# A 32-batch transformer layer: one order of steps per engine, two pieces of work placed on other engines

**Profile.** The page is one execution under the profiler, slowest core; times in us unless marked ns, Lnnn a source line. Parts: engine busy times, 40 slices in busy tenths (PEclk is TensorE's granted clock), DMA queues, the critical chain, the costliest instruction groups (busy, mean ns, idle before and its releaser), DMA issues. The chain is left out here.

```text
span 2428.3 us, 57742 instructions
## 1 busy us (share of the span) xinstructions
PE 2162.9 (89%) x19280; PEld 1652.3 (68%) x19370; DVE 2030.8 (84%) x8045; ACT 1647.4 (68%) x4609; POOL 1500.9 (62%) x1614
## 2 busy tenths in 40 slices
PE   4689999999999999999999999999999999999864
PEld 3566767677777767777776777777677777767642
DVE  4778788888888888888888888888888898888864
ACT  2366677776677777767777776777776677777642
POOL 2346566666766666666666666666666666666543
PEclk9899999999999999999999999999999999999986
DMA  3110010101110010111001001110100110010100
GB/s 99 61 30 25 19 36 25 34 25 28 34 34 25 26 34 25 28 34 34 25 26 34 25 27 34 34 25 26 34 25 27 34 34 25 26 34 23 29 14 9
DMA packets 85395, 74.62 MB, mean 31 GB/s; under 512 B 18544, under 2 KB 79344, under 8 KB 85104
## 3 DMA queue, kind: packets, MB, share of 16 engines
q1 hardware_dynamic: 85104, 70.93, 10.6%
HBM read 45.72 MB, written 8.39 MB: 22 GB/s over the span
## 5 line engine op out<-in xcount | busy, mean ns | idle before, releaser
L1152 ACT ACTIVATE prob<-prob,nmax 128x256 f32<-128x256 f32 x1024 | 508.5, 500 | 215.7 <-DVE nmax L879 215.5
L1240 POOL TENSOR_TENSOR prob<-prob,precs 128x512 f32<-128x512 f32 x512 | 524.0, 1042 | 200.3 <-DVE precs L886 197.8
L879 DVE CUSTOM_DVE_ANT_0 prob<-bank,alibi 128x256 f32<-128x256 f32 x1024 | 372.2, 420 | 51.7 <-PE bank L579 51.0
L475 PE MATMUL bank<-ident,prob 128*128 128x128 f32 x2048 | 315.8, 277 | 18.7 <-ACT pT L1159 13.9
L1159 ACT COPY pT<-bank 128x512 f32<-128x512 f32 x512 | 299.8, 586 | 40.0 <-PE bank L475 39.9
L1176 ACT ACTIVATE px<-px,nmx 128x128 f32<-128x128 f32 x1024 | 313.5, 391 | 19.1 <-DVE nmx L988 17.0
L475 PEld LDWEIGHTS bank<-ident,prob 128*128 128x128 f32 x2048 | 236.4, 141 | 81.5 <-issue 39.9
L598 PE MATMUL bank<-pT,v_sb 128*64 128x256 f32 x2048 | 252.0, 388 | 5.9 <-DVE xtok L899 5.2
L988 DVE CUSTOM_DVE_ANT_0 px<-bank,mask 128x128 f32<-128x128 f32 x1024 | 225.9, 286 | 20.0 <-PE bank L658 11.2
L487 PE MATMUL bank<-w_hi,x_hi 128*128 128x256 f32 (+1 forms) x512 | 193.3, 377 | 50.8 <-DVE by_sin L860 26.8
L1305 POOL TENSOR_SCALAR hq<-hh 128x1024 bf16<-128x1024 f32 x64 | 233.1, 3642 | 5.6
(11 more groups left out here) (209 smaller groups left out, 6042.6 us busy)
## 6 DMA issues: line engine op xcount, KB each, us to landing
raw<-in_xT SPq DMA_DIRECT2D x32, 256.0 KB, 2.7
kx_tok<-in_ctx SPq DMA_DIRECT2D x32, 256.0 KB, 3.0
xtok<-in_x SPq DMA_DIRECT2D x32, 256.0 KB, 2.8
raw<-in_ctxT SPq DMA_DIRECT2D x32, 256.0 KB, 3.4
kx<-k_sin SPq DMA_DIRECT2D x256, 32.0 KB, 2.0
vs<-vx SPq DMA_DIRECT2D x64, 128.0 KB, 2.3
out_y<-x SPq DMA_DIRECT2D x32, 256.0 KB, 2.1
cellk<-in_cell SPq DMA_DIRECT2D x32, 64.0 KB, 3.6
```

Of the source, the lines that this page charges most:

```text
L475: last = nc.tensor.transpose(bank[:, n * P:(n + 1) * P], src, ident[:])
L879: v.tensor_tensor_reduce(out=prob[:, (2 * p + q) % SLOTS, c, :], in0=psum[SCORES[c]][:, q * L:(q + 1) * L], in1=alibi[:, p % 2, :], scale= ...
L1152: nc.scalar.activation(prob[:, (2 * p + q) % SLOTS, c, :], prob[:, (2 * p + q) % SLOTS, c, :], ACT.Exp, bias=nmax[:, i:i + 1], scale=-1.0, ...
L1240: g.tensor_tensor(prob[:, n % SLOTS, :, :], prob[:, n % SLOTS, :, :], precs[:, 2 * n:2 * n + 2].unsqueeze(2).to_broadcast([P, 2, L]), ALU. ...
```

**Old kernel.**

- time before, median of 3 runs: 2421.6 us
- the profiled execution, its span: 2430.4 us, 2428.3 us
- TensorE matmul busy: 2162.9 us (89%), 19280 instructions
- TensorE weight loads busy: 1652.3 us (68%)
- VectorE busy: 2030.8 us (84%), 8045 instructions
- ScalarE busy: 1647.4 us (68%), 4609 instructions
- GpSimd busy: 1500.9 us (62%), 1614 instructions
- DMA engines: 31 GB/s on the mean, busy 11%
- granted TensorE clock, mean: 0.975 of full

**Computes.**

```python
# 1: self-attention, 16 query heads over 4 key heads of width 64
q = rope(x @ Wq); k = rope(x @ Wk); v = x @ Wv      # rope(q) = q * cos + rotate_half(q) * sin
attn = softmax(q @ k.T / sqrt(64) + slopes * (key - query))
x = layernorm(x + (attn @ v) @ Wo)
# 2: cross-attention, 16 heads of width 16; windows of 64 see themselves and the one before;
#    causal, and only where the cells of query and key are equal
q, k, v = rotary(proj(ln(x), Wq)), rotary(proj(ln(ctx), Wk)), proj(ln(ctx), Wv)
x = layernorm(x + proj(ln(softmax(where(mask, q @ k.T / 4, MIN)) @ v), Wo))
# 3: feed-forward, inner width 1024
def act_quant(x):
    scale = 127 / clip(max(abs(x), axis=-1), 1e-5)
    return clip(round(x * scale), -128, 127) / scale
bitlinear = lambda x, w: act_quant(x) @ weight_quant(w)
x = layernorm(x + bitlinear(silu(bitlinear(x, Wg)) * bitlinear(x, Wu), Wd))
```

**Patch.** Each engine gets a list of its own for head, body and tail; an engine without part in a step no longer has it in its list. Semaphores start at zero; a wait that needs nothing is a wait for a semaphore that GpSimd raises first. HC goes from GpSimd to VectorE. In step Q, ScalarE copies the projection from PSUM to qtok, GpSimd multiplies that by the cosines in place and then adds the sines' product, and VectorE makes the sines' product alone, once the copy is made. ScalarE makes one exponential at the start. The steps' other work is what it was.

```diff
@@ -27,7 +27,6 @@
-CREDIT = 2
 SLOTS = 4
 
 
@@ -41,7 +40,7 @@
 COUNT = dict(
     xT_loaded=16, xtok_loaded=16, ctx_loaded=16, ctxT_loaded=16, cell_loaded=64, kx_filled=128, vs_loaded=32, stored=16,
 
-    x_hi=1, x_lo=1, proj_mm=5, V_mm=1, rot_prod=10, rot_sum=5, v_ready=1, kT_mm=1, k_hi=1, k_ready=1, qT_mm=4, q_hi=4, q_ready=4,
+    x_hi=1, x_lo=1, proj_mm=5, V_mm=1, rot_prod=6, rot_sum=5, q_raw=4, q_cos=4, v_ready=1, kT_mm=1, k_hi=1, k_ready=1, qT_mm=4, q_hi=4, q_ready=4,
     S_mm=8, s_neg=32, p_exp=32, p_recip=16, p_norm=16, T_mm=16, pT_ready=16, O_mm=4, oT_hi=4, oT_ready=4, W_mm=2, y_half=1, y_ready=1,
 
     y_st=2, y_mv=2, y_eps=3, y_rstd=1, x1_norm=1, x1_ready=1, NX_mm=1, yT_hi=1, yT_ready=1, QX_mm=1, qx_prod=1, qx_rot=1, QXT_mm=1, qxT_ready=1,
@@ -64,110 +63,253 @@
-BODY = [
-    (2, 'R', 12), (2, 'R', 13), (2, 'S', 7), (2, 'W', 0), (2, 'load_ctx'), (3, 'TX', 1, 1), (3, 'SX', 3), (2, 'mask'),
...
-HEAD = [
-    (0, 'first', 0), (0, 'first', 1), (0, 'load_cell'), (0, 'tables', 0), (0, 'load_xT'), (0, 'X'), (0, 'V'),
...
+BODY = {
+    "sp": [
+        (2, 'load_ctxT'), (2, 'load_xtok'), (1, 'load_cell'), (4, 'store'), (0, 'load_xT'), (1, 'load_ctx'),
+        (2, 'load_vs'), (2, 'fill_kx'),
+    ],
+    "pe": [
+        (4, 'HT', 0), (3, 'TX', 1, 1), (3, 'SX', 3), (2, 'T', 13), (3, 'OX', 0), (3, 'TX', 2, 0), (1, 'kT'),
+        (3, 'TX', 2, 1), (4, 'D', 0), (2, 'T', 14), (4, 'HT', 1), (3, 'TX', 3, 0), (1, 'qT', 1), (4, 'D', 1),
+        (3, 'TX', 3, 1), (1, 'S', 0), (3, 'OX', 1), (1, 'Q', 0, 2), (3, 'BX', 0), (2, 'T', 15), (1, 'S', 1), (2, 'KV', 0),
...
+    "dve": [
+        (2, 'S', 6), (3, 'SX', 0), (2, 'R', 12), (2, 'W', 0), (2, 'R', 13), (3, 'SX', 1), (1, 'qT', 0), (2, 'S', 7),
+        (4, 'HC', 0), (3, 'SX', 2), (4, 'HS', 1), (4, 'HT', 0), (2, 'O', 2), (4, 'HC', 1), (2, 'R', 14), (2, 'R', 15),
+        (3, 'SX', 3), (1, 'kT'), (4, 'D', 0), (4, 'HT', 1), (4, 'D', 1), (2, 'mask'), (1, 'S', 0), (4, 'ZS'),
...
+    "act": [
+        (2, 'T', 11), (3, 'SX', 1), (3, 'TX', 0, 1), (2, 'S', 7), (3, 'TX', 1, 0), (2, 'O', 2), (2, 'T', 12),
+        (3, 'TX', 1, 1), (3, 'SX', 2), (3, 'OX', 0), (3, 'TX', 2, 0), (1, 'kT'), (2, 'T', 13), (3, 'TX', 2, 1),
+        (3, 'SX', 3), (3, 'TX', 3, 0), (3, 'TX', 3, 1), (1, 'qT', 1), (2, 'C'), (2, 'T', 14), (3, 'OX', 1), (1, 'S', 0),
+        (1, 'Q', 0, 2), (2, 'T', 15), (1, 'S', 1), (2, 'O', 3), (1, 'T', 0), (3, 'NO'), (1, 'Q', 1, 2), (4, 'out'),
...
+    "pool": [
+        (2, 'R', 12), (2, 'R', 13), (4, 'HS', 0), (2, 'CS'), (4, 'HS', 1), (2, 'R', 14), (2, 'R', 15), (2, 'C'),
+        (1, 'R', 0), (1, 'R', 1), (1, 'R', 2), (1, 'Q', 0, 2), (4, 'ZS'), (3, 'OS'), (1, 'Q', 1, 2), (3, 'FS'),
+        (1, 'R', 3), (2, 'KV', 1), (1, 'R', 4), (3, 'QN'), (0, 'X'), (2, 'YS'), (1, 'R', 5), (2, 'X1'), (1, 'R', 6),
+        (0, 'K'), (1, 'R', 7), (2, 'QX'), (1, 'R', 8), (1, 'R', 9), (0, 'Q', 0, 1), (1, 'R', 10), (1, 'R', 11),
+        (0, 'Q', 1, 1),
+    ],
...
@@ -175,7 +317,7 @@
 
 EMPTIED = {
     ("K",): ("rot_prod", 1), ("V",): ("v_ready", 0),
-    ("Q", 0, 1): ("rot_prod", 3), ("Q", 1, 1): ("rot_prod", 5), ("Q", 0, 2): ("rot_prod", 7), ("Q", 1, 2): ("rot_prod", 9),
+    ("Q", 0, 1): ("rot_prod", 2), ("Q", 1, 1): ("rot_prod", 3), ("Q", 0, 2): ("rot_prod", 4), ("Q", 1, 2): ("rot_prod", 5),
     ("kT",): ("k_ready", 0), ("W", 0): ("y_half", 0), ("W", 1): ("y_ready", 0), ("NX",): ("yT_ready", 0), ("QX",): ("qx_prod", 0), ("QXT",): ("qxT_ready", 0),
     ("load_xT",): ("x_lo", 0), ("load_ctxT",): ("c_lo", 0), ("KXT",): ("kxT_ready", 0), ("NO",): ("noT_ready", 0),
     ("PO",): ("y2_ready", 0), ("XQ",): ("xqT_ready", 0), 
@@ -199,27 +341,21 @@
     return bank in (XSCORES if kind == "SX" else SCORES if kind == "S" else (RAW,) if kind in ("load_xT", "load_ctxT") else (BANKS.get(kind),))
 
 
-FILL = max(x[0] for x in BODY) + 1
-LAST = B + min(x[0] for x in BODY)
-
-
-def freed(sem, bank, part, n, it):
-
-    before = part[:n]
-    if part is BODY:
-        before = [(it - 1 - lag, *step) for lag, *step in BODY] + [(it - lag, *step) for lag, *step in before]
-    elif part is TAIL:
-        before = [(LAST - 1 - lag, *step) for lag, *step in BODY] + before
-    for batch, *step in reversed(before):
+FILL = max(x[0] for steps in BODY.values() for x in steps) + 1
+
+
+def order(engine):
+
+    return HEAD[engine] + [(it - lag, *step) for it in range(FILL, B) for lag, *step in BODY[engine]] + TAIL[engine]
+
+
+def freed(sem, bank, steps, n):
+
+    for batch, *step in reversed(steps[:n]):
         if holds(step[0], bank) or (step == ["prep", 5] and bank == 7):
             name, k = EMPTIED[tuple(step)]
-            return sem[name], (batch + CREDIT) * COUNT[name] + (k + 1)
-    return sem["x_hi"], 1
-
-
-def batches(part, it):
-
-    return [(n, it - x[0] if part is BODY else x[0], *x[1:]) for n, x in enumerate(part)]
+            return sem[name], batch * COUNT[name] + k + 1
+    return sem["begun"], 1
 
 
 def build(nc, a, out):
@@ -243,10 +380,12 @@
         psum = [ctx.enter_context(nc.psum_tensor(f"bank{i}", [P, 512], F32)) for i in range(8)]
 
         def at(name, batch, k=0):
-            return sem[name], (batch + CREDIT) * COUNT[name] + (k + 1)
+
+            count = batch * COUNT[name] + k + 1
+            return (sem[name], count) if count > 0 else (sem["begun"], 1)
 
         def landed(name, batch):
-            return sem[name], (batch + CREDIT + 1) * COUNT[name]
+            return at(name, batch, COUNT[name] - 1)
 
         QKV = (2 * KV + H) * HD
         w_hi = sb("w_hi", [P, KT, QKV], F32R)
...
-            for name, n in COUNT.items():
-                pe.sem_inc(sem[name], CREDIT * n)
             pe.wait_ge(pool_consts, POOL_CONSTS)
-            run(HEAD)
-            for it in range(FILL, LAST):
-                run(BODY, it)
-            run(TAIL)
+            run(order("pe"))
@@ -850,13 +981,10 @@
                     elif kind == "Q":
                         t, c = args
                         n = 2 * c + t - 1
-                        heads = bank[:].rearrange("p (h n) -> p h n", h=8)
                         halves = bank[:].rearrange("p (h a n) -> p h a n", h=8, a=2)
                         sines = by_sin[:].rearrange("p (h a n) -> p h a n", h=8, a=2)
                         dve.wait_ge(*at("rot_sum", b, n - 1))
-                        dve.wait_ge(*at("proj_mm", b, n))
-                        v.tensor_tensor(qtok[:, t, :].rearrange("p (h n) -> p h n", h=8), heads,
-                                        rope[:, 0, t:t + 1, :].to_broadcast([P, 8, HD]), ALU.mult).then_inc(sem["rot_prod"], 1)
+                        dve.wait_ge(*at("q_raw", b, n - 1))
                         v.tensor_tensor(sines, halves[:, :, ::-1, :],
                                         rope[:, 1, t, :].rearrange("p (o a n) -> p o a n", o=1, a=2).to_broadcast([P, 8, 2, HD // 2]),
                                         ALU.mult).then_inc(sem["rot_prod"], 1)
@@ -1073,6 +1201,11 @@
                         v.tensor_scalar(hs[:, 4, t:t + 1], hs[:, 1, t:t + 1], 1.0 / 127.0, wk1[:, 2:3], ALU.mult, ALU.mult).then_inc(sem["quant_h"], 1)
                         dve.wait_ge(*at("quant_h", b, 4 * t + 2))
                         v.tensor_scalar(hs[:, 3, t:t + 1], hs[:, 2, t:t + 1], 127.0, ax[:, 5, t:t + 1], ALU.mult, ALU.mult).then_inc(sem["hs_ready"], 1)
+                    elif kind == "HC":
+                        t, = args
+                        dve.wait_ge(*at("hq_shift", b, t))
+                        dve.wait_ge(*at("HT_mm", b, t - 1))
+                        v.tensor_scalar(hq[:], hh[:, t, :], MAGIC, 127.0, ALU.subtract, ALU.min).then_inc(sem["hq_ready"], 1)
                     elif kind == "HT":
                         t, = args
                         dve.wait_ge(*at("HT_mm", b, t))
@@ -1131,6 +1261,11 @@
                         for t in range(TT):
                             ins = nc.scalar.activation(y3[:, t, :], y3[:, t, :], ACT.Identity, bias=z_bias[:, t:t + 1], scale=z_rstd[:, t:t + 1])
                         ins.then_inc(sem["out_ready"], 1)
+                    elif kind == "Q":
+                        t, c = args
+                        n = 2 * c + t - 1
+                        act.wait_ge(*at("proj_mm", b, n))
+                        nc.scalar.copy(qtok[:, t, :], bank[:]).then_inc(sem["q_raw"], 1)
                     elif kind == "V":
                         act.wait_ge(*at("O_mm", b - 1, 3))
                         act.wait_ge(*at("V_mm", b))
@@ -1197,17 +1332,17 @@
                         nc.scalar.activation(hh[:, t, c * 512:(c + 1) * 512], bank[:], ACT.Tanh, scale=ax[:, 4, t:t + 1])\
                             .then_inc(sem["tanh_ready"], 1)
 
-            run(HEAD)
-            for it in range(FILL, LAST):
-                run(BODY, it)
-            run(TAIL)
+
+            act.wait_ge(pool_consts, 4)
+            nc.scalar.activation(psums[:, 0:1], minus_half[:, 0:1], ACT.Exp)
+            run(order("act"))
 
         @block.gpsimd
```

(98 more changed lines are left out.)

**Estimate beforehand.** TensorE's idle time, 4.8 us per batch, was taken as the bound, 135 us at most. Of it 2.0 us per batch, 56 us in all, plus 4 us from the ends gave 2422 - 60 = 2362 us, range 2315 to 2415.

**After the run.** The edit saved 5.4% of the run time.

The kernel after took 2293.8 us (median of 4 runs, 2287.6 to 2296.1) beside 2423.7 us for the kernel before on the same chip: a ratio of 0.946, 95% interval 0.944 to 0.949. That is 130 us less, where 60 were forecast.

What follows compares the result with a forecast made beforehand.

Steps and rivals of the forecast that it cites:

- The direction: Whole kernel: faster than before, chance 0.79; within 0.3% 0.08; slower 0.13.
- the bound: TensorE in the steady stretch: only its idle time can be won, 4.8 us x 28 periods = 135 us at most.
- the gain per batch: Steady batches: 2.0 us less per batch, 56 us in all.
- TensorE's 1.6 us per batch for the 8-bit cast: TensorE's wait for GpSimd's hq: a cast 2.8 us shorter should remove most of the 1.6 us per batch.
- "a little more" for the orders: Each engine's own order should take a little more off TensorE's idle time; no separate size given.
- the queries' cosine product: Moved to GpSimd: bank emptied in 0.59 + 0.68 us against 0.69 + 0.68; chain about 0.5 us longer, hidden by the order.
- strongest way to the other side: Independent orders block engines, ScalarE's copies delay exponentials and PSUM evictions: 0.8 us more idle per batch, 2445 us; slower 0.13.
- VectorE's load: VectorE, per batch: gives up four products of 0.69 us, gains two casts of about 0.8 us: 1.1 us less.
- The ends: Start and end of the kernel: 4 us from first steps put differently and TensorE's start-up additions removed.

**Why the prediction was wrong.**

**The direction and the bound were right.** The prediction saw TensorE at about 65.8 us of work and 4.8 us of idle time per batch, and took that idle time as all that the middle could give. TensorE now works 65.7 and stands idle 1.4 us per batch, so the bound was nearly reached. It does the same matmuls.

**The step that failed is the gain per batch: 2.0 us were counted, 3.7 us were measured** (a period of 70.8 us became 67.1), and the reason given for most of it is not the one that the runs show. The sum was built on one wait that was seen, TensorE's 1.6 us per batch for the 8-bit cast, which a shorter cast was to remove, with "a little more" for the orders and nothing for the queries' cosine product:

- *The cast.* It did get shorter, from 3.64 to 0.69 us, but with the cast alone put back on GpSimd the new kernel took 2303.9 us against 2293.8, with a period of 67.1 us in both. With each engine's own list and all work at its old place, the 3.64 us cast included, TensorE no longer waited for it. With the cast alone moved in the old kernel the time was 2459.7 us, 39 us more than before. The wait for the cast belonged to the place of the steps in the one list, not to the length of the cast.
- *The orders.* One list makes every engine take its part of a step at the same place. With a list of its own for each engine and all work at its old place the kernel took 2366.6 us, 58 us less than before, with a period 1.4 us shorter.
- *The queries' cosine product.* The prediction gave it nothing of the sum, as VectorE was not taken for a limit. With the product put back on VectorE, from ScalarE's copy, the new kernel took 2377.5 us instead of 2293.8: 2.9 us more of VectorE's busy time per batch made the period 2.9 us longer. Between the kernels with own lists that have the cast on GpSimd and differ in the product's place alone, 2366.6 and 2303.9 us, it is worth 63 us: VectorE's busy time and the period both differ by 2.3 us per batch. VectorE was busy only 87 to 89% of the time in the slower kernel of each pair, but its instructions come in order and wait for others, and that idle time, 8.7 us per batch with the cast on GpSimd and 7.6 with the cast on VectorE, could not be used. This holds until TensorE is in the way: the new kernel has 1.1 us more of VectorE's work than the one with the cast put back, and the same period, as TensorE is idle for only 1.4 us in both.

**The main cause of the measured outcome** is the two together: own lists, and the cosine product taken off VectorE. With both pieces of work moved and the old single list kept, the kernel took 2560.0 us, 135 us more than before; with own lists the same work gives 2293.8 us. Under the single list VectorE stood 5.8 us per batch for the ScalarE copy that it now depends on, and the period grew by 4.3 us. Only 1.5 of these are idle time of TensorE; 2.7 are its own matmuls, 68.6 instead of 65.8 us per batch at a granted clock of 0.97 and 0.95, where it had been 1.00 and 0.99. So the new waits under the single list cost less by themselves than the slower matmuls that came with them; that the waits bring the clock down is argued. TensorE's new order alone does not make the gain: kept to the letter, with VectorE, ScalarE and GpSimd made to follow it in a crude merge, it took 2635.3 us. The prediction named this as its strongest way to the other side (engines blocking one another, ScalarE's copies late) and gave it to the independent orders; the runs show it for the single list.

**VectorE's load** was forecast 1.1 us per batch lower and came out 2.4 lower (2030.8 to 1954.5 us of busy time for 32 batches). The casts were sized nearly rightly (0.8 forecast, 0.69 measured). Another 0.9 us came from steps that were not touched: the two operations per batch that make the cross-attention's mask took 38.8 us in 32 batches before and take 19.6 now, and the cast of the cells 14.3 and 5.0 us. Moving the 8-bit cast alone, in the old list, brought them down as far (19.7 and 5.2 us), and so did own lists with all work at its old place (19.7 and 5.1). In the kernel before such a mask ran while GpSimd was at work on its normalisations (start and length in us):

```profile
1032.65 2.04 POOL L1240 TENSOR_TENSOR prob<-prob,precs 128x512 f32<-128x512 f32 x2
...
1033.75 1.35 DVE L975 SCALAR_TENSOR_TENSOR mask<-cellk,cellqf,pen 128x128 f32<-128x128 int32 x2
```

In the kernel after the same pair took 0.61 us, and GpSimd's next operation began 1 us after its end:

```profile
1052.81 0.61 DVE L1103 SCALAR_TENSOR_TENSOR mask<-cellk,cellqf,pen 128x128 f32<-128x128 int32 x2
...
1054.41 1.30 POOL L1362 TENSOR_TENSOR c_lo<-raw,c_hi 128x512 fp32r<-128x512 f32 x1 [6.89 <-ACT c_hi L1252]
```

The Trainium skill (SBUF — State Buffer, SBUF: two separate sides) states that a VectorE operation with two SBUF inputs and a GpSimd operation that reads SBUF exclude each other for a whole instruction. These two places agree with it; no run here moves the mask alone.

**The ends** were forecast at 4 us. TensorE's idle time fell by 6 us in the first 180 us and by 8 in the last stretch. The first matmul begins at 12.5 instead of 20.8 us. In the kernel before SyncE issued its transfers with a gap (start and length in us):

```profile
2.11 0.43 SPq L407 DMA_DIRECT2D px<-in_wqkv  x1
10.21 0.38 SPq L439 DMA_DIRECT2D cellq<-in_cell  x1
...
13.50 0.43 SPq L426 DMA_DIRECT2D raw<-in_xT  x1
```

The transfer at 10.21 us waits on a semaphore that only TensorE's start-up additions raise, and the inputs stand behind it. In the kernel after they are issued at once:

```profile
3.06 0.43 SPq L546 DMA_DIRECT2D px<-in_wqkv  x1
3.54 0.43 SPq L565 DMA_DIRECT2D raw<-in_xT  x1
```

The kernels with own lists and without the start-up additions begin their matmuls at 12.4 to 12.8 us, those with one list and the additions at 20.4 to 20.8. The additions were not put back alone, so how much of this is theirs and how much is the new order of the loads is open.

**What stays open.** The own lists hold for the work at its new place. With the work put back they were not made anew, so part of the 63 and 84 us may be an order that no longer fits rather than VectorE's load itself. That VectorE's busy time and the period rose alike in both pairs (2.3 and 2.3 us, 2.9 and 2.9 us) speaks for the load. Why TensorE's clock was granted lower in the kernels with the single list and moved work was not tried by a run of its own.

**What to carry to other kernels.**

Where engines share one list of steps, a wait that the trace shows is a wait of that list: making the operation behind it shorter can win next to nothing (10 us here, with own lists) or lose (39 us, with the one list), and moving work to another engine can turn into a wait of an in-order engine for it (135 us). Move the work and give each engine its own order together, and measure both alone. An engine that is busy for 89% of the time behind many short waits can be the limit beside one at 94%: what was put on it came back in the period one to one, 2.9 us for 2.9; once TensorE was at 98%, 1.1 us less on it won nothing. And split a longer period into TensorE's idle and busy time: here more of the loss was slower matmuls than waits.

**What the runs showed of the hardware.**

- On GpSimd the multiply and add of 1024 fp32 columns takes 1.12 us, the subtract and minimum of the same columns with a bf16 output 3.64 us; VectorE makes the latter in 0.69 us. Which of operation and output type makes it long was not tried.
- The same VectorE operation, cosines times a 512-column tile, took 685 ns from PSUM and on the mean 848 ns from SBUF, with a median of 682 and up to 1500 ns. One of 1.32 us began at 1026.99 us, while a GpSimd normalisation ran until 1027.77; two of 0.68 us (1034.67, 1060.74) began with GpSimd idle.
- TensorE's granted clock from 600 to 1200 and from 1200 to 1800 us did not follow the amount of its idle time: 1.00 with 1.4, 3.1 and 4.0 us of idle time per batch, 1.00 and 0.99 with 5.0, but 0.97 and 0.99 with 4.5 (one list, cast moved), 0.97 and 0.95 with 6.5 and 0.97 with 10.8.
- Two waits of 1.11 and 1.01 us with 1.09 us of matmuls between them stood right ahead of a stretch of 4 us with a granted clock of 0.57, in which sixteen matmuls took 3.53 instead of 1.95 us. In the kernel with both pieces of work moved under one list the same place shows waits of 1.12 and 1.01 us and 3.63 us.
